# A shared expert written out in four blocks, between the pieces of a routing chain

**Profiler page.** The page is one execution under the profiler, slowest core; times in us unless marked ns, Lnnn a source line. Parts: engine busy times, 40 slices in busy tenths (PEclk is TensorE's granted clock), DMA queues, the critical chain, the costliest instruction groups (busy, mean ns, idle before and its releaser), DMA issues. The chain is left out here.

```text
span 2132.6 us, 38344 instructions
## 1 busy us (share of the span) xinstructions
PE 1793.9 (84%) x13228; PEld 1110.4 (52%) x13228; DVE 975.3 (46%) x1901; ACT 650.6 (31%) x1181; POOL 510.4 (24%) x599
## 2 busy tenths in 40 slices
PE   6985849998988814899966999987966998999987
PEld 5872412222222203687744777763432447888866
DVE  4576958886776525222212554444656111111111
ACT  3651414775655612322210111111220001222221
POOL 1002352243333311434430110110012002332332
PEclk9997967999999965899987999998997999999999
DMA  3005979465666448365543000003323106485662
GB/s 121 20 36 191 299 207 162 94 110 100 123 108 113 93 103 275 75 166 114 114 69 101 16 15 15 15 16 132 110 86 127 40 20 202 104 256 118 183 135 35
DMA packets 137763, 235.61 MB, mean 110 GB/s; under 512 B 23424, under 2 KB 69688, under 8 KB 136368
## 3 DMA queue, kind: packets, MB, share of 16 engines
q1 hardware_dynamic: 94096, 155.72, 28.2%
q0 software_dynamic: 24192, 53.46, 12.5%
q10 hardware_dynamic: 19392, 25.43, 3.3%
HBM read 166.43 MB, written 67.73 MB: 110 GB/s over the span
## 5 line engine op out<-in xcount | busy, mean ns | idle before, releaser
L1856 PEld LDWEIGHTS moe_gu_ps<-moe_xsT,moe_wgu 128*128 128x128 f32 (+1 forms) x3104 | 360.9, 188 | 45.2 <-issue 42.9
L1856 PE MATMUL moe_gu_ps<-moe_xsT,moe_wgu 128*128 128x128 f32 (+1 forms) x3104 | 363.6, 277 | 5.2 <-issue 3.8
L969 DVE TENSOR_REDUCE xatt_neg_max<-xatt_s_ps 128x1 f32<-128x512 f32 x512 | 319.6, 683 | 90.9 <-PE xatt_s_ps L895 90.5
L1028 ACT ACTIVATE xatt_probs<-xatt_s_ps 128x1024 f32<-128x1024 f32 x256 | 250.9, 1020 | 129.0 <-PE xatt_s_ps L912 128.8
L895 PE MATMUL xatt_s_ps<-xatt_k,xatt_q 102*128 102x512 bf16 x512 | 192.1, 415 | 59.8 <-DMA xatt_v<-v_aug 30.2
L1864 PE MATMUL moe_y_ps<-moe_wd,moe_act_t 128*128 128x512 f32 (+1 forms) x388 | 184.5, 607 | 15.1 <-DVE moe_act_t L2037 15.1
L1915 ACT ACTIVATE moe_gate<-moe_gu_ps 128x128 f32<-128x128 f32 (+1 forms) x194 | 53.6, 276 | 401.5 <-PE moe_gu_ps L1856 401.4
L2042 DVE TENSOR_SCALAR moe_y<-moe_y_ps,moe_slot_weight 128x512 f32 x77 | 57.8, 751 | 240.6 <-PE moe_y_ps L1864 128.2
L2037 DVE TENSOR_TENSOR moe_act_t<-moe_gate,moe_gu_ps 128x128 f32<-128x128 f32 (+1 forms) x194 | 54.9, 286 | 243.5 <-ACT moe_gate L1915 242.4
L895 PEld LDWEIGHTS xatt_s_ps<-xatt_k,xatt_q 102*128 102x128 bf16 x512 | 41.7, 99 | 226.9 <-DVE xatt_neg_max L969 139.2
L912 PE MATMUL xatt_s_ps<-xatt_q,xatt_k 105*128 105x512 bf16 x512 | 157.9, 392 | 2.0 <-ACT xatt_probs L1028 0.5
(11 more groups left out here) (248 smaller groups left out, 2503.3 us busy)
## 6 DMA issues: line engine op xcount, KB each, us to landing
moe_wd<-in_moe_w_down SPq DMA_DIRECT2D x24, 512.0 KB, 7.4
moe_wgu<-in_moe_w_gate SPq DMA_DIRECT2D x16, 704.0 KB, 4.7
moe_wgu<-in_moe_w_up SPq DMA_DIRECT2D x16, 704.0 KB, 7.1
v_aug<-xproj_v_out POOLq DMA_DIRECT2D x8, 1024.0 KB, 5.9
xatt_v<-v_aug SPq DMA_DIRECT2D x32, 256.0 KB
xatt_inv<-inverses SPq DMA_DIRECT2D x32, 256.0 KB, 4.4
moe_xn<-moe_ln_xn ACTq DMA_DIRECT2D x8, 1024.0 KB, 4.3
k_parts<-xproj_part ACTq DMA_DIRECT2D x16, 384.0 KB, 6.5
```

The costliest lines, as they stand in the source:

```text
L969: nc.vector.tensor_reduce(neg_max[g % 2][:, j:j + 1], s1_ps[:, bank], AX.X, ALU.max, negate=True).then_inc(max_done, 1)
L1028: nc.scalar.activation(probs[:, u % 4], s2_ps[:, u % 2], ACT.Exp).then_inc(exp_done, 1)
L1856: mm = nc.tensor.matmul(gu_ps[0:size, m, g * P:(g + 1) * P], wgu[s][:, g, c, at:at + size], xsT[:, c], start=(c == 0), stop=(c == DC - 1))
```

**Old kernel.**

| | before |
|---|---|
| median of three runs | 2138.9 us |
| profiled execution, its own time | 2134.34 us |
| its span | 2132.6 us |
| PE / DVE / ACT / GpSimd busy in the span | 84% / 46% / 31% / 24% |
| PE busy, 1600 to 1640 us (granted clock 0.76) | 26.06 of 40 us |
| PE busy, 1680 to 1720 us (granted clock 1.00) | 40.00 of 40 us |
| one sum of a shared block (DVE, L2030, 128x512) | 0.69 us |
| one copy of a gathered tile (ACT, L1904, mean) | 0.62 us |
| DVE's linked operations after the ranks, then its six table operations | 1627.82 to 1634.01, then to 1646.1 us |

**Task.**

```python
def _swiglu(x, wg, wu, wd):
    return jax.nn.silu(x @ wg.T) * (x @ wu.T) @ wd.T
logits = flat @ gate_w.T
probs = jax.nn.softmax(logits, axis=-1)
_, top_idx = jax.lax.top_k(logits + expert_bias, 2)
top_w = jnp.take_along_axis(probs, top_idx, axis=-1)
top_w = top_w / jnp.sum(top_w, axis=-1, keepdims=True)
combine = jnp.sum(jax.nn.one_hot(top_idx, E) * top_w[..., None], axis=1)
out = jnp.zeros_like(flat)
for e in range(E):
    out = out + combine[:, e:e + 1] * _swiglu(flat, w_gate[e], w_up[e], w_down[e])
out = out + _swiglu(flat, sw_gate, sw_up, sw_down)
```

**Change tried.** In the second mixture PE's and DVE's loops over the blocks are written out. On DVE the first two products of block 0 stand before the wait for the ranks; the third product and the sums of block 0 stand between the linked operations and the table operations; block 1 stands behind the three table operations of the first choice, block 2 behind those of the second, and block 3 behind the three operations that write the slots. On PE block 3 stands behind the table matmuls. The matmul that counts writes to a free part of t_ps instead of to y_ps, in both mixtures. ACT and GpSimd keep their order.

```diff
 # PE
+                def shared_block(b):
+                    for m in range(FT):
+                        shared_up(b, m)
+                    shared_down(b)
...
-                nc.tensor.matmul(y_ps[:, 0, 0:E], ones[:], count[:], start=True, stop=True).then_inc(rank_full, 1)
+                nc.tensor.matmul(t_ps[:, NT * E:NT * E + E], ones[:], count[:], start=True, stop=True).then_inc(rank_full, 1)
                 if shared is not None:
                     for m in range(2, FT):
                         shared_up(0, m)
                     shared_down(0)
-                    with pe.Fori(1, BLOCKS) as b:
-                        for m in range(FT):
-                            shared_up(b, m)
-                        shared_down(b)
+                    for b in range(1, BLOCKS - 1):
+                        shared_block(b)
...
                 mm.then_inc(table_full, 1)
                 if shared is not None:
+                    shared_block(BLOCKS - 1)
                     pe.wait_ge(s_added, JT * BLOCKS + 2)
 # DVE
+                def shared_product(b, m):
+                    n, size = FT * b + m, FC[m][1]
+                    dve.wait_ge(s_gated, n + 1)
+                    dve.wait_ge(s_out, 1 + JT * b)
+                    nc.vector.tensor_tensor(s_act[0:size, m], s_gate[0:size], gu_ps[0:size, 2 * (m % 2) + 1],
+                                            ALU.mult).then_inc(s_acted, 1)
+
+                def shared_sums(b):
+                    for j in range(JT):
+                        dve.wait_ge(s_out, 1 + JT * b + j + 1)
+                        at = x[:, (JT * b + j) * D:(JT * b + j + 1) * D]
+                        nc.vector.tensor_tensor(at, at, y_ps[:, j % 2], ALU.add).then_inc(s_added, 1)
+
+                def shared_tokens(b):
+                    for m in range(FT):
+                        shared_product(b, m)
+                    shared_sums(b)
+
+                if shared is not None:
+                    dve.sem_inc(s_added, 2)
+                    dve.sem_inc(s_out, 1)
+                    for m in range(2):
+                        shared_product(0, m)
                 dve.wait_ge(rank_full, 1)
-                link(nc.vector.tensor_scalar(tiles_i[:], y_ps[:, 0, 0:E], float(P - 1), None, ALU.add))
+                link(nc.vector.tensor_scalar(tiles_i[:], t_ps[:, NT * E:NT * E + E], float(P - 1), None, ALU.add))
...
+                if shared is not None:
+                    for m in range(2, FT):
+                        shared_product(0, m)
+                    shared_sums(0)
                 for k in range(TOP):
...
                     nc.vector.tensor_tensor(values[k][:, :, 0], tile_hot[k][:], along(ids[:], A),
                                             ALU.mult).then_inc(hot_done, 1)
-
-                if shared is not None:
-                    dve.sem_inc(s_added, 2)
-                    dve.sem_inc(s_out, 1)
-                    with dve.Fori(0, BLOCKS) as b:
...
+                    if shared is not None:
+                        shared_tokens(k + 1)
...
                 nc.vector.tensor_scalar(slot_row[:], r_ps[:, 2 * A:3 * A], pad_id[:], None, ALU.add).then_inc(slots_set, 1)
+                if shared is not None:
+                    shared_tokens(BLOCKS - 1)
                 expert_tiles(dve, expert)
```

More of the change, by code:

```diff
@@ L1810, in shared_up @@
                             mm = nc.tensor.matmul(gu_ps[0:size, 2 * (m % 2) + g], sgu[:, g, c, at:at + size],
-                                                  xT[:, c, bass.ds(b * BLK, BLK)], start=(c == 0), stop=(c == DC - 1))
+                                                  xT[:, c, b * BLK:(b + 1) * BLK], start=(c == 0), stop=(c == DC - 1))
                     mm.then_inc(s_full, 1)
```

**Forecast.** The prediction took PE to bound the stretch from block 0 to the end, with two holes to fill. Its terms, 18.5 + 2.7 + 4 + 1 = 26 us, led to 2112.5 us, range 2106 to 2119.

**Outcome.** The kernel now needs 1.2% less time.

| | before | after |
|---|---|---|
| median | 2138.99 us (4 runs, 2136.0 to 2140.89) | 2113.88 us (4 runs, 2111.08 to 2113.96) |
| profiled execution, its own time | 2134.34 us | 2113.95 us |
| its span | 2132.6 us | 2112.1 us |
| first matmul of block 0 to the end of the span | 521.30 us | 497.26 us |

The ratio is 0.9881, with a 95% interval of 0.9864 to 0.9898: 25 us faster. In 19 later runs the kernel before had a median of 2137.02 us, so the gain is known to some 2 us. The spans differ by only 20.5 us because block 0 began at 1611.30 us of the span before and at 1614.84 after; ahead of it these two differ only in where the first mixture's count is written, and in the eight traces of this study block 0 began between 1608.04 and 1617.90. So traces are compared from block 0's first matmul on: 24.04 us were gained there.

The account below looks back on a forecast made before the run.

Parts of the forecast that it names:

- PE's 19.05 us of standing still in block 0 close, less 0.5 us for a product: Before block 0's third chunk: early products fit around the ranks, so the chunk follows at once; 18.5 us in the sum.
- 2.7 us of clock in the third chunk: Block 0's third chunk: its 16 matmuls fall from 9.57 us at clock 0.76 to 6.87 us, gaining 2.7 us.
- Block 3, placed behind the table matmuls, hides the slots and the gathers, which gains 4 us of the 7.94 between those matmuls and the first expert matmul: Ahead of the first expert matmul: last sum, store issue, two copies and transposes stay, 4 us of 7.94; gain 4 us.
- The shorter hole gives back 1 us of the first tile's clock: First expert tile, gate and up: the shorter hole may return part of 3.06 us of cold clock; counted 1 us.
- The way to a slower kernel: written-out code could stall PE by over 9 us per block: Code run once must be fetched, stalling PE in three blocks: 2140 us or more, say 2145; slower by over 0.2%: 0.03.
- the opposite idea: Rival in the written-out run: the loops' branches and address registers cost most of the 25 us, about 2115 us; no chance given.

**Why the prediction was right, and which terms were mis-sized.**

The kernel became 25.1 us faster, 2138.99 to 2113.88 us (ratio 0.9881, 0.9864 to 0.9898). The prediction was 2112.5 us, 2106 to 2119. The traces show 24.0 us less from the first matmul of the shared expert's block 0 to the end. The large terms of the prediction held; two small ones did not.

**The main cause** is DVE's order around block 0. Before, the first product of the shared expert stood behind DVE's whole routing chain and its six table operations, which alone take 12 us; PE had done two chunks and the ranks and then stood idle for 19.05 us. With the first two products ahead of the ranks, and the third product and the sums ahead of the table operations, the idle time is zero. With block 3 put back ahead of the table matmuls and the rest of the change kept, the kernel took 2112.76 us, as fast as the whole change, beside 2137.02 of the kernel before.

**PE's 19.05 us of standing still in block 0 close, less 0.5 us for a product.** The idle time closed in full: it is zero, and the down matmuls of block 0 take 10.54 us where the other blocks take 10.49, so the 0.5 us did not appear. Both halves of the reordering are needed: with the two early products alone 10.62 us of the idle time stayed and the kernel took 2127.17 us.

**2.7 us of clock in the third chunk.** The mechanism was right, the size 0.2 us too large: 9.57 us became 7.09. The prediction took 6.87 us for this chunk in a running block, a third of a row of the chain of work, which leaves out the overlap with the matmuls before; the timeline shows 7.09. Before the change PE ran this chunk after 19 us of standing still, at a granted clock of 0.50 in its first 3.3 us and 0.76 over 10 us; now it follows other matmuls at 1.00, its higher level of 2.4 GHz. This is the cost of idle time that the idle time itself does not show: about 2.5 us here on 19. The Trainium skill (TensorE: Matmul & The Clock Gate, What's actually happening) says that the throttled state is the default and that activity releases it; the 0.76 behind the idle time and the 1.00 without it agree.

**Block 3, placed behind the table matmuls, hides the slots and the gathers, which gains 4 us of the 7.94 between those matmuls and the first expert matmul.** Mis-sized: it gained 2.5, and 5.49 us stayed. The last sum, the store's issue, the copies and the transposes took 3.6 us, where 4 were estimated. The missing term is PE's own: 1.88 us in which it waited for nothing that the profile shows, between the ready transposed tokens and the first expert matmul. PE's two register loads of expert 0's bounds stand there, behind the transposes in its program. With the two loads moved ahead of block 3 the 1.88 us fell to 0.04, in one run. They stood behind the transposes before the change too, and cost 0.04 us. The time from the start of the transposes to the ready tokens, which covers them, shrank only from 1.72 to 1.28 us, so at most 0.44 of the 1.88 us is lost cover; for the rest the loads took longer than before, and why is open.

**The shorter hole gives back 1 us of the first tile's clock.** Missed: gate and up of the first expert tile took 8.49 us, before 8.38. In the six other traces with 4.96 to 7.95 us between the last matmul ahead of the transposes and the first expert matmul the tile took between 7.11 and 8.41, with no order by the hole's length, so a shorter hole did not buy a part of the clock. The tile lost what it ran at the lower level: the granted clock was 0.50 until about 6 us into it in the changed kernel and in the kernel before, and until about 3 us into it in the run where it took 7.11. With the hole at 3.64 us, in one trace, the clock stayed at 1.00 and the tile took 5.58 us.

The terms of the sum are 18.5, 2.7, 4 and 1, or 26.2 us. The misses of 0.2, 1.5 and 1.1 us, less the 0.5 us that the product did not cost, make 2.3 us, which is the way to the 24.0 us of the traces within 0.2. That the forecast lies within 1.4 us of the measured median is in part luck: the later runs of the kernel before alone move its median by 2 us. The whole second half of the change, block 3 behind the table matmuls, was worth 1.6 us when made alone (2135.39 beside 2137.02, ratio 0.9989, 0.9978 to 1.0000) and nothing that can be measured on top of the first half.

**The way to a slower kernel: written-out code could stall PE by over 9 us per block.** It did not: with the loops written out and the old order kept the kernel took 2137.19 us beside 2137.02 (ratio 1.0001, 0.9988 to 1.0013), and the blocks took 20.77 and 10.49 us, beside 20.76 and 10.49 in the loop. This also answers the opposite idea. The Trainium skill (Runtime: NRT & Kernel Launch, Instruction fetch mechanics) warns that a taken branch can force a fetch from outside the instruction window before execution goes on, and names this as a reason to unroll. In these loops of three passes on PE and four on DVE, with a pass of some 31 us, nothing of that kind shows, and unrolling gained nothing.

**What to carry to other kernels.**

When an engine stands still for a product of another engine, look at what that other engine's program puts ahead of the product, not at how busy it is: DVE was busy 46% of the span, and its order cost PE 21.5 us, 19.05 of standing still and 2.5 at the lower clock. Put work that nobody awaits yet (here the table operations) behind the small operations that feed the bottleneck, and check on both sides of the move that each next product still has slack. Before counting on a shorter wait, list what the engine's own program still has to do between the wait and the next matmul, such as register loads. Here two of them cost nothing visible before the change and 1.88 us after it, and with the two moved up one trace was 5.8 us shorter, more than block 3's new place had gained (0.9 us in the traces on top of the rest, 3.3 us alone).

**What the runs showed of the hardware.**

- A hole on PE costs more than its length, but not in proportion. Behind holes of 4.96 to 7.95 us ahead of the first expert tile the tile lost 1.6 to 3.0 us against the 5.48 of a later one; behind one of 3.64 us it lost 0.1. Much of the cost comes after the idle time has ended: in the changed kernel the granted clock was 1.00 until about 1 us before the tile, so that the hole as a whole shows 0.94, and 0.50 in the tile's first 6 us, so that the tile shows 0.63.
- The same one-hot operation on DVE (128x800) took 2.31 us while GpSimd worked on values and 0.98 us while it did not. Before, GpSimd was idle under the first of the two and busy under most of the second:

```profile
1634.01 0.99 DVE L2009 TENSOR_TENSOR moe_tile_hot<-moe_iota,moe_tile 128x800 f32<-128x800 f32 x1
1639.36 2.31 DVE L2009 TENSOR_TENSOR moe_tile_hot<-moe_iota,moe_tile 128x800 f32<-128x800 f32 x1
```

```profile
1638.56 2.26 POOL L2063 TENSOR_TENSOR moe_values<-moe_tile_hot,moe_row 128x800 f32<-128x800 f32 x1
```

In the changed kernel it is idle under both. The first took 0.98 us at 1649.24, and the second:

```profile
1680.17 0.99 DVE L2040 TENSOR_TENSOR moe_tile_hot<-moe_iota,moe_tile 128x800 f32<-128x800 f32 x1
```

GpSimd's operations on values run there from 1650.32 to 1656.05 us and from 1681.24 to 1687.02. This took 1.3 us off DVE, none of it on the path that sets the end after the change. No run tried the two apart, so that GpSimd is the reason is read from the timing alone.
